# One block of a patch transformer on one core: blocks of two batches with channels on partitions and 64x64 matmul tiles

**Trace summary.** One profiled execution on the slowest core, in us unless ns is written; L12 is line 12 of the kernel. 1 busy time (PEld: TensorE's weight loads), 2 busy tenths in 40 slices (PEclk: granted clock), 3 DMA queues, 4 the chain that ended last, 5 costly groups with the idle time before them and its releaser, 6 DMA issues.

```text
span 316.3 us, 4573 instructions
## 1 busy us (share of the span) xinstructions
PE 270.6 (86%) x1303; PEld 124.4 (39%) x1303; DVE 211.1 (67%) x594; ACT 126.7 (40%) x247; POOL 94.6 (30%) x99
## 2 busy tenths in 40 slices
PE   3185697899999999899999998999999999976860
PEld 3133474645434434443444344434443353321220
DVE  0044473743778788877788878777887787683743
ACT  1003102250663276407632764076426733634330
POOL 0000102100461156115611650155126502721451
PEclk9996579589999999999999999999999999999995
DMA  8960000959100997091009961910092019108400
GB/s 182 204 265 2 0 1 0 195 97 227 21 1 4 200 218 133 17 232 38 0 4 218 213 116 31 223 32 0 7 232 48 0 45 220 24 6 187 96 1 17
DMA packets 22629, 29.68 MB, mean 94 GB/s; under 512 B 5080, under 2 KB 13784, under 8 KB 22488
## 3 DMA queue, kind: packets, MB, share of 16 engines
q1 hardware_dynamic: 22616, 29.53, 44.1%
HBM read 28.21 MB, written 1.31 MB: 93 GB/s over the span
## 4 chain that ended last, share of the span: by engine, by line
PE 61%; DVE 17%; DMA 10%; issue 4%; ACT 3%; POOL 1%; SPq 1%; POOLq 0%; DVEq 0%; ACTq 0%
PE zb L464 19%; PE yb L471 16%; PE A L382 9%; DMA xt<-in_x 5%; DMA gbs<-router_weights 5%; PE B L434 5%; DVE prod L776 4%; PE B L452 2%; DVE gsm L755 2%; PE A L371 2%; PE A L394 1%; PE B L371 1%; PE B L444 1%; DVE acc L781 1%; PE yb L521 1%
## 5 line engine op out<-in xcount | busy, mean ns | idle before, releaser
L607 ACT ACTIVATE hr<-zb,par 128x512 f32<-128x512 f32 x128 | 80.6, 681 | 76.8 <-PE zb L464 76.4
L921 POOL TENSOR_TENSOR acc<-acc,prod 128x512 f32<-128x512 f32 x48 | 62.0, 1292 | 85.1 <-DVE prod L776 83.7
L464 PE MATMUL zb<-xs,w1raw 64*128 64x512 f32 x256 | 85.0, 649 | 1.2 <-ACT hr L607 0.8
L471 PE MATMUL yb<-hr,w2s 128*64 128x512 f32 x256 | 71.6, 613 | 3.2 <-ACT hr L607 1.8
L301 POOL TENSOR_TENSOR st<-st,mhalf 128x4 f32<-128x4 f32 x24 | 24.5, 1019 | 109.3 <-DVE st L297 108.7
L776 DVE SCALAR_TENSOR_TENSOR prod<-yb,par,gbs 128x512 f32<-128x512 f32 x56 | 41.7, 747 | 16.4 <-PE yb L471 10.4
L464 PEld LDWEIGHTS zb<-xs,w1raw 64*128 64x128 f32 x256 | 26.9, 186 | 37.8 <-ACT hr L607 25.3
L382 PE MATMUL A<-xt,wf 128*128 128x512 f32 x64 | 32.1, 647 | 7.9 <-DMA xt<-in_x 7.9
L471 PEld LDWEIGHTS yb<-hr,w2s 128*64 128x64 f32 x256 | 16.3, 135 | 41.0 <-issue 24.3
L382 PEld LDWEIGHTS A<-xt,wf 128*128 128x128 f32 x64 | 12.5, 205 | 25.7 <-issue 25.7
L434 PE MATMUL B<-G,kv 128*64 128x256 f32 x128 | 20.3, 401 | 0.0
(11 more groups left out here) (169 smaller groups left out, 317.3 us busy)
## 6 DMA issues: line engine op xcount, KB each, us to landing
gbs<-router_weights SPq DMA_DIRECT2D x32, 512.0 KB, 7.8
xt<-in_x SPq DMA_DIRECT2D x8, 1024.0 KB, 11.4
w1raw<-in_w SPq DMA_DIRECT2D x1, 1024.0 KB, 14.4
out_tokens<-fo SPq DMA_DIRECT2D x8, 128.0 KB, 6.6
cst<-in_consts SPq DMA_DIRECT2D x1, 608.0 KB, 4.5
grev<-in_time_row SPq DMA_DIRECT2D x1, 512.5 KB, 12.5
w2s<-in_w SPq DMA_DIRECT2D x1, 512.0 KB, 14.9
par<-in_small SPq DMA_DIRECT2D x1, 317.5 KB, 14.6
```

What stands on the lines that cost most here:

```text
L464: mm(zb[:, k, :], w1raw[rows, e, :], xs[rows, c, :], start=True, stop=True).then_inc(z_ps, 1)
L471: last = mm(yb[D * k:D * k + D, p % 2, :], w2s[:, 2 * p + k, :], hr[:, 2 * (p % 2) + k, :], start=True, stop=True)
L607: fn(hr[:, 2 * (p % 2) + k, :], zb[:, k, :], ACT.Relu, bias=b1T[:, 2 * p + k:2 * p + k + 1]).then_inc(relu_done, 1)
L921: pool.tensor_tensor(acc[:, c, :], acc[:, c, :], prod[:, p % 2, :], ALU.add).then_inc(prod_used, 1)
```

**Timings so far.**

| quantity | before |
|---|---|
| time of the profiled execution | 318.13 us |
| its span on the core | 316.3 us |
| TensorE matmul (PE) busy | 270.6 us, 86% |
| TensorE weight load (PEld) busy | 124.4 us, 39% |
| VectorE (DVE) busy | 211.1 us, 67% |
| ScalarE (ACT) busy | 126.7 us, 40% |
| GpSimd (POOL) busy | 94.6 us, 30% |
| chain that ended last, by engine | PE 61%, DVE 17%, DMA 10% |
| HBM read and written | 28.21 MB and 1.31 MB |

**Task.**

```python
def tok(x, W):                       # x (4, 64 chan, 128 time, 64 vars)
    patches = 16 patches of 16 steps, stride 8 (edge padded)
    f = rfft(patches)                # real and imaginary parts side by side
    return concat(f.real, f.imag) @ W.T          # (4, 64*16 tokens, 64)

def attn(x):                         # x: layer-normed tokens, D = 64
    xx = shift_by_one_token(x)
    k = exp(clip((x*mk + xx*(1-mk)) @ Wk)); v = (...) @ Wv; r = (...) @ Wr
    wkv = einsum('tu,buc->btc', W_time, k*v)     # lower triangular, 1025 x 1025
    return (sigmoid(r) * wkv / cumsum(k)) @ Wo

def ffn(x):                          # 16 experts, hidden 128
    top2 of x @ gate_w + gate_b, softmax over the two
    h = relu(einsum('bsh,ehf->bsef', x, w1) + b1)
    out = einsum('bsef,efh->bseh', h, w2) + b2
    y = x + sum of the two chosen experts, weighted
    return layernorm(y)*gamma + beta

h = concat(cls, tok(x)); h = h + attn(layernorm(h)); h = h + ffn(layernorm(h))
```

**Modification.** Units become 4 blocks of 2 x 512 tokens: block k holds the same half of two batches, one batch (g = 0, 1) on partitions 0 to 63 and the other on 64 to 127, channels on partitions throughout. The 64 channels are rotated by a matrix whose first vector is the mean, so that a layer norm needs no centring: the weights are rotated at the start, row 0 is left out, and the variance is a matmul of the squares with a column of 1/64. The gates (times the norm's scale) are multiplied into each expert's input `xg`; the rows of gates carry the norm's scale and standard deviation, and b1 stands in the weights' row 0. Each expert's matmuls are four 64x64 tiles per layer, over 1024 tokens; the results of all 16 experts are summed in PSUM, with b2 by a matmul. GpSimd's additions go, and so do most transposes. The order of the work is unrolled from a list: a FILL for the first two blocks and most of the first half of the other two, then 64 expert steps (4 blocks x 16), with the rest placed between them. Up to step 15 `z` has one buffer, later two. A second pair of batches of x is loaded at the start too.

Core of the diff:

```diff
+FILL = (
+    ("E", 0), ("P", 0), ("C", "x"), ("E", 1), ("V1", 0), ("C", "kv"), ("BC", 0), ("GR", 0), ("C", "c0"), ("KV", 0), ("C", "att"), ("R", 0),
+    ("V1", 1), ("KT", 0), ("BC", 1), ("E", 2), ("W", 0), ("KV", 1), ("R", 1), ("AT", 0), ("KT", 1), ("S2", 0),
+    ("C", "norm"), ("LG", 0), ("E", 3), ("W", 1), ("LT", 0), ("WR", 0), ("AT", 1), ("S2", 1), ("G", 0), ("GT", 0), ("W2", 0),
+    ("C", "turn"), ("V1", 2), ("LG", 1), ("C", "z"), ("LT", 1), ("BC", 2), ("C", "gates"), ("G", 1), ("GT", 1),
+    ("V1", 3), ("KV", 2), ("C", "spread"), ("R", 2), ("BC", 3), ("C", "y"), ("KT", 2),
+    ("X", 0), ("X", 1), ("I", 0), ("X", 2),
 )
+BETWEEN = {
+    0: (("KV", 3),), 1: (("W", 2),), 2: (("R", 3),), 3: (("AT", 2), ("KT", 3)), 4: (("S2", 2),), 5: (("LG", 2),),
+    6: (("W", 3),), 7: (("LT", 2),), 8: (("AT", 3),), 9: (("G", 2), ("S2", 3)), 10: (("GT", 2), ("LG", 3)),
...
+TWO_FROM = 16
+def order():
+    yield from FILL
+    for n in range(NS):
+        if n + 1 < NS:
+            yield ("I", n + 1)
+        if n + 3 < NS:
+            yield ("X", n + 3)
+        if n % NE == 0:
+            yield ("B2", n // NE)
+        yield ("O", n)
+        yield from BETWEEN.get(n, ())
...
             sp.dma_start(cst[:, :], consts).then_inc(l_cst, 16)
+            load_x(0, 0, 9, l_xlo)
+            load_x(1, 0, 9, l_xlo)
             sp.dma_start(par[:, :], small).then_inc(l_par, 16)
+            load_x(0, 9, 16, l_xhi)
+            load_x(1, 9, 16, l_xhi)
             sp.dma_start(grev[:, :], ...).then_inc(l_G, 16)
+            load_x(2, 0, 16, l_x1)
+            load_x(3, 0, 16, l_x1)
             sp.dma_start(w1raw[:, :, :], w1).then_inc(l_w1, 16)
...
+            def expert_in(n):
+                e, pair = n % NE, z_pair(n)
+                pe.wait_ge(xg_ok, n + 1)
...
+                elif n < TWO_FROM:
+                    pe.wait_ge(relu_ok, n)
+                else:
+                    pe.wait_ge(relu_ok, n - 1)
...
+                for f in range(2):
+                    cols = slice(D * f, D * f + D)
+                    for g in range(2):
+                        rows = slice(D * g, D * g + D)
+                        last = mm(ps[cols, pair + g, :], w1r[rows, e, cols], xg[rows, n % 3, :], start=True, stop=True)
+                last.then_inc(z_ps, 1)
+            def expert_out(n):
+                e = n % NE
+                pe.wait_ge(relu_ok, n + 1)
...
+                for f in range(2):
+                    rows = slice(D * f, D * f + D)
+                    for g in range(2):
+                        last = mm(ps[D * g:D * g + D, BANK_Y + f, :], w2r[rows, e, :], hr[rows, n % 2, g, :],
+                                  start=e == 0 and f == 1, stop=e == NE - 1, skip_group_check=True)
+                last.then_inc(o_ps, 1)
...
+            def relu(n):
+                pair = z_pair(n)
+                act.wait_ge(z_ps, n + 1)
...
+                fn(hr[:, n % 2, :, :], ps[:, pair:pair + 2, :], ACT.Relu).then_inc(relu_ok, 1)
...
+            def gate(n):
...
+                tt(xg[:, n % 3, :], h[:, k, :], gbs[:, k % 2, e, :], ALU.mult).then_inc(xg_ok, 1)
```

More of the change, by code:

```diff
@@ L220, in ln_sems @@
[L220 to L226, removed]
+        ps = ctx.enter_context(nc.psum_tensor("ps", [P, 8, UT], F32))
@@ L229, in build @@
                                       "out")]
[L231 to L237, removed]
-            return bank[:, :].rearrange("p (i s d) -> p s i d", s=2, d=D)[:, half, :, :]
-        def reuse(eng, semaphore, value):
-            if not (isinstance(value, int) and value <= 0):
-                eng.wait_ge(semaphore, value)
-        def settle(eng, semaphore, value):
-            eng.wait_ge(semaphore, value)
-            eng.sem_inc(settled, 1)
@@ L251, in fill @@
-        def fill(a1, a2, cls):
-            for step in FILL:
-                if step[0] == "C":
-                    cls(step[2])
-                else:
-                    (a1 if step[0] == "A1" else a2)(step[1], step[1], step[2])
-        def run(a1, a2, m, cls, u, c, with_a1, with_a2):
-            for stage, step, *pair in WINDOW:
-                if stage == "A1" and with_a1:
-                    a1(u + 2, c, step)
-                elif stage == "A2" and with_a2:
-                    a2(u + 1, 1 - c, step)
-                elif stage == "M" and pair == [NPAIR]:
-                    if with_a2:
-                        m(u + 1, 1 - c, step, 0)
-                elif stage == "M":
-                    m(u, c, step, pair[0] if pair else None)
-                elif stage == "C" and not with_a2:
-                    cls(step)
@@ L354, in _ @@
-            for u in range(NU - 4, NU):
-                if u + 1 < NU:
-                    spread_gates(u + 1, (u + 1) % 2)
-                store(u, u // 2, u % 2)
+            sp.dma_start(w2raw[:, :, :], w2).then_inc(l_w2, 16)
+            sp.wait_ge(b2_ok, 4)
+            sp.wait_ge(zero_ok, 5)
+            for g in range(2):
+                for i in range(NT):
+                    rows = slice(D * g + NE * i, D * g + NE * i + NE)
+                    sp.dma_start(b2_bd[rows, i, g, :], b2r[:, 0, :]).then_inc(l_b2, 16)
@@ L358, in _ @@
+            sp.wait_ge(b1_ok, 1)
+            sp.wait_ge(w1_ok, 4)
+            for g in range(2):
+                sp.dma_start(w1r[D * g:D * g + 1, :, :], b1r[:, :]).then_inc(l_b1, 16)
+            spread_gates(0)
+            spread_gates(1)
+            spread_gates(2)
+            store(0)
+            spread_gates(3)
+            store(1)
             sp.wait_ge(c_fo, 1)
@@ new lines, in broadcast1, with kv @@
+            def broadcast1(k):
+                pe.wait_ge(rx_ok, k + 1)
+                for i in range(NT):
+                    last = pe.transpose(ps[:, bank_of(k), P * i:P * i + P], rx[:, k % 2, 2 * i:2 * i + 2, :], ident)
+                last.then_inc(bc_ps, 1)
+            def kv(k):
+                pe.wait_ge(xx_ok, k + 1)
+                if k == 0:
+                    pe.wait_ge(x0_ok, 1)
+                    pe.wait_ge(b1_ok, 1)
+                else:
+                    pe.wait_ge(kv_ok, k)
+                if k == 3:
+                    pe.wait_ge(er_ok, 3)
+                for i in range(NT):
+                    t = UT * (k % 2) + P * i
+                    for part in range(2):
+                        for g in range(2):
+                            rows = slice(D * g, D * g + D)
+                            last = mm(ps[:, PAIR_A + g, P * i:P * i + P], XX[rows, k // 2, t + 1 - part:t + 1 - part + P],
+                                      wrot[rows, 192 * part:192 * part + P], start=part == 0, stop=part == 1)
+                last.then_inc(kv_ps, 1)
@@ new lines, in r @@
+            def r(k):
+                pair = PAIR_R if k < 2 else PAIR_A
+                pe.wait_ge(xx_ok, k + 1)
+                if k == 0:
+                    pe.wait_ge(c_C0sb, 1)
+                elif k == 1:
+                    pe.wait_ge(er_ok, 1)
+                else:
+                    pe.wait_ge(kv_ok, k + 1)
+                for part in range(2):
+                    for half in range(2):
+                        for g in range(2):
+                            rows, to = slice(D * g, D * g + D), D * (g ^ half)
+                            t = UT * (k % 2) + UT // 2 * half + 1 - part
+                            last = mm(ps[to:to + D, pair + half, 0:UT // 2], wrot[rows, 192 * part + P:192 * part + 192],
+                                      XX[rows, k // 2, t:t + UT // 2], start=part == 0, stop=part == 1)
+                last.then_inc(r_ps, 1)
@@ new lines, in turn_k, with wkv @@
+            def turn_k(k):
+                pe.wait_ge(exp_ok, k + 1)
+                for i in range(NT):
+                    last = pe.transpose(ps[:, bank_of(k), P * i:P * i + P], kt[:, k % 2, i, :, :], ident)
+                last.then_inc(kt_ps, 1)
+            def wkv(k):
+                c = k % 2
+                pe.wait_ge(kv_ok, k + 1)
+                pe.wait_ge(sk_ok, k + 1)
+                if k == 0:
+                    pe.wait_ge(G_ok, 1)
+                n_src = NT * (c + 1)
+                for j in range(n_src):
+                    late = max(0, P * j - UT * c)
+                    ahead = UT * c + late - P * j
+                    for g in range(2):
+                        last = mm(ps[D * g:D * g + D, bank_of(k), late:UT], kvs[:, k - c + j // NT, j % NT, g, :],
+                                  G[:, ahead:ahead + UT - late], start=j == 0, stop=j == n_src - 1,
+                                  skip_group_check=True)
+                last.then_inc(w_ps, 1)
@@ new lines, in attend, with logits @@
+            def attend(k):
+                pe.wait_ge(rw_ok, k + 1)
+                pe.wait_ge(wo_ok, 4)
+                mm(ps[:, bank_of(k), :], wor[:, :, :], rw[:, k % 2, :], start=True, stop=True).then_inc(at_ps, 1)
+            def logits(k):
+                bank = ps[:, bank_of(k), :]
+                pe.wait_ge(h1_ok, k + 1)
```

(171 more changed lines are left out.)

1017 lines of the change are left out of this document (484 added, 533 removed), and 21 rows, old and new, of tables (BETWEEN, FILL, WINDOW).

**Effect.** The kernel now needs 1.1% more time.

The changed kernel takes 323.62 us, the median of 19 runs (320.03 to 325.89), against 319.82 us before: a ratio of 1.0111, 95% interval 1.0078 to 1.0144. It is slower by about 1%. The forecast was 268 us. The ratio leaves out, for each kernel, the runs more than 1.5% above its fastest, and the trace of the changed kernel is that of the fastest of its 19 runs.

A forecast was written before the change was run, and what follows sets the result against it. TensorE was taken to bound the kernel, busy 34.31 of 35 us mid-kernel. Fill 92 + steps 132 + other matmuls 32 + tail 12 = 268 us, between 246 and 298 us; faster by over 2% with chance 0.87.

The forecast's parts named there:

- The term of 40 us: Before the first expert, after x at about 50 us: embedding, attention, router and gates through DRAM; experts begin near 92 us.
- The steps: 64 expert steps, each four quarter tiles per layer: 2.07 us a step, 132 us, 25 us less than before.
- Behind the first expert: After experts begin near 92 us: 132 us of steps, about 32 us of other matmuls, a 12 us tail.
- The way to the other side: Expert steps: 16 serial weight loads at 186 ns make 2.98 us a step, 58 us more, kernel 326 us; slower overall 0.08.

**Why the prediction was wrong.**

**The main cause.** The saving was real and the waiting grew by as much. TensorE's work at full clock (busy time x granted clock) fell from 260.6 to 229.1 us, 31.5 us less; its idle time rose from 45.7 to 62.6 us, and what it loses by running at the half clock (the rest of its busy time) from 10.0 to 26.1 us, together 33.0 us more. The span went from 316.3 to 317.8 us. Both losses arise ahead of the first expert, which moved from 63.6 to 149.4 us: before, small units were staggered, and 31.1 us of TensorE work stood ahead of the experts; now blocks two batches wide, and a fill with the embedding of all four, put 80.0 us there, with 47.3 us of waits (23.9 us before) and 22.1 us of half clock (8.6 us before) between. In that part there is no expert step to fill a wait, as the experts of one unit did for the next ones before. That the order of the list is a part of it was shown by experiment: seven steps of the later blocks moved behind the first expert, with the same work, brought 306.5 us, a ratio of 0.959 instead of 1.011: 13.9 us of the span, 11.7 of idle time and 3.3 of half clock, less 1.1 us of work. Moving the embedding of blocks 2 and 3 behind it as well gave nothing more (312.5 us). How the rest of the 47.3 us of waits divides among the steps of the fill stays open.

**The step that failed** was that, once x had come at about 50 us, "embedding, attention, router, and the gates' way through DRAM then take some 40 us more, so experts begin near 92 us". They began at 149.4 us, 57 us later, and the time came out 56 us above the forecast. The term of 40 us measured 97 us. All input loads had ended by about 52 us (219 GB/s from 50 to 52 us, 16 GB/s in the next 2 us), so that part held; but x was not what block 2's embedding waited for: it began at 65.72 us, when TensorE came to it. From 52 to 149.4 us TensorE had 56 us of work at full clock, more than the whole term, lost 18 us to the half clock and was idle for 23 us. The 40 us were put down without a sum of that work, and neither TensorE's waits nor its clock had a term in them. The critical view shows the pieces one behind the other, here the longest (start us, us, what; the kernel after):

```profile
50.86 3.75 PE ps L554 x4
54.91 3.74 PE ps L380 x32
65.79 8.90 PE ps L336 x32
74.79 2.18 PE ps L419 x16
83.76 6.80 PE ps L336 x32
90.65 5.64 PE ps L419 x32
...
101.01 3.51 PE ps L523 x4
...
115.33 6.92 PE ps L569 x32
```

L336 is an embedding, L380 the keys and values, L419 an attention sum, L523 the rotation of weights, L554 and L569 the cls token. And the last wait ahead of the experts was a matter of order: the loads of block 0's gates were issued from 116.8 us (a load takes 9.4 us, so an estimate of 126 us for the first), yet the first product with them stands at 148.7 us on VectorE, behind a running sum and a reciprocal of 3.35 us for block 2.

**The steps.** Forecast 2.07 us a step if four quarter tiles (64 rows by 64 columns) overlap as well as two half tiles (64 by 128 or 128 by 64); measured 1.72 us in steady state. With half tiles put back a step took 2.07 us and the kernel 333.0 us. So the forecast was right that quarter tiles overlap, and too careful: layers of quarter tiles, all of one shape, follow each other every 0.86 us, and pairs of half tiles of one shape in a row every 0.84 us (6.71 us for the 8 pairs of an embedding); layers of two shapes in turn take 1.01 to 1.06 us. The Trainium skill, "TensorEngine Tiling (Array Packing)", Key Properties, has it that a change of tiling mode drains the array and that different tiles can load weights and multiply in parallel; these rows agree with both.

**Behind the first expert** the forecast was 132 us of steps, 32 us of other matmuls and a tail of 12 us, 176 us together; measured 168.4 us. That the sums are close is in part luck: 64 steps at 1.72 us are 110 us, 22 us less than forecast, and the other 58 us stand against the forecast's 44 us. The first block takes 62.0 us of it, with one buffer for z and the attention of the last two blocks between its steps, the next two 32.8 us each, and the last 40.8 us with the tail.

**The way to the other side** was to be 16 weight loads a step, one after the other at 186 ns. A load of a small tile takes 134 ns and is hidden beneath the matmuls: a step took 1.72 us, not 2.98 us. That the time ended near the 326 us of that way is chance.

**The clock** was left out of the sum. It stood at 0.50 from 110 to 130 us, and the half clock cost 26.1 us of the span in all (10.0 us before). With 17 matmuls added that nobody reads, in TensorE's waits, it cost 20.3 us, and the kernel took 316.3 us, a ratio of 0.983 in place of 1.011. The Trainium skill ("TensorE: Matmul & The Clock Gate", What's actually happening) says that "the default state is throttled, and activity releases the throttle"; that the added matmuls made the half clock cost less agrees with it. A busy TensorE in a trace is not yet the full clock: with those matmuls in place, a stretch in which it was busy for 7.00 of 7.00 us with one-column matmuls still ran at 0.50.

**What to carry to other kernels.**

Add up the work that stands ahead of the first steady step as carefully as the steady step itself: here blocks twice as large and a list in place of staggered units put 86 us more ahead of the first expert, which ate the 84 us gained behind it, and the forecast allowed 40 us for a stretch that held 56 us of TensorE's work. For an engine that bounds the kernel, compare work at full clock, time lost to the half clock and idle time: the first tells whether the idea was good (31.5 us), the other two what the order of the work makes of it. Starting the main stage early is no gain in itself: the first seven steps moved brought 306.5 us, and with the embedding moved too the experts began 10 us earlier still and the kernel took 312.5 us. And ask of each queue, SyncE's too, what stands ahead of the step that you want early: a list turned round for TensorE left block 0's gates waiting 15 us behind another copy.

**What the runs showed of the hardware.**

- TensorE can read 100% busy and yet fall to the half clock: through a stretch of 16 one-column matmuls of the cls token (32 records) it was busy for 7.00 of 7.00 us at a granted clock of 0.50 (1.2 GHz); the stretches just before, with 512-column matmuls among their work, stood at 0.97 to 1.00.
- Work that nobody reads made a kernel faster: 17 extra matmuls, 16 us more work of TensorE, in its waits ahead of the first expert, took 4.4 us off the stretch that they stood in, and the kernel's ratio went from 1.011 to 0.983.
- Four 64x64 float32 tiles over 512 columns each take 0.86 us from start to start, less than two half tiles of the same array area in turn with another shape (1.01 and 1.06 us), and much the same as a pair of half tiles in a row of one shape (0.84 us for 480 or 512 columns, from 16 matmuls in 6.71 us).
